# The last group's value products of an attention kernel, cut in two halves of TensorE's rows

## The chip, the cores and the metric

The kernel runs on one core of a Trainium2 chip. The metric is device time in microseconds (us) for one execution. The kernel before took 712.67 us, the median of three runs (710.23, 712.67 and 715.25).

## What is computed

The reference is one Flamingo-style block on 2048 tokens of width 256 (float32):

```
x = x + tanh(g_xattn) * cross_attention(layernorm(x), context)   # 16 heads of 16, 1601 keys
x = x + tanh(g_ffn)   * ffn(layernorm(x))                        # 704 hidden, 8-bit rounding
```

The attention softmaxes 2048 x 1601 scores for each of 16 heads, multiplies them with the values, and projects the result. The second part rounds its input, its weights and its hidden layer to 8 bits, with one scale for the whole input; that scale needs the maximum over all tokens, so nothing of it can start before the attention is complete for every token.

## The kernel before

**Tiling.** Queries are cut into 4 blocks of 512, heads into 4 groups of 4. A pair of block and head group is called a group here and has a number n from 0 to 15. Keys are cut into 13 tiles of 128, kt from 0 to 12 (the last has 65 keys). A score tile is one head, one key tile and 512 queries; there are 52 to a group and 832 in all, and tile i of group n is numbered from 52 n.

**A key tile's work.** TensorE forms four score tiles (`score_tile`, L762): 64 rows of the array each, heads alternating between rows 0 to 63 and rows 64 to 127. ScalarE takes the exponential of each from PSUM into `probs` (L621). TensorE multiplies the four with the values (`product`, L773): the weights are 128 keys x 32 columns (16 of values, 16 of ones, which give the softmax's sums), one head to each of the array's four column strips, in float32, so that each call is two weight loads and two matmuls. The sum over the key tiles builds up in PSUM bank 3 (`SCR`).

**Order.** Each engine has an instruction stream written out by hand. In groups 0 to 13 and the first part of 14, TensorE also computes score maxima for later groups (L746). These are done when group 14 is half through. From there on (`if n >= NB * NG - 2`) each key tile is: four scores, the product of a key tile that was scored earlier, and on some key tiles an extra piece of later work (`EXTRA`): "o", the output projection of finished tokens (L829), after key tiles 7, 9 and 11 of group 14 and 0, 2 and 4 of group 15; "w", transposes of 8-bit weights (L837, L844), after key tiles 5 to 10 of group 15; "d" (L824) after 11; "p" (L818) after 12. When group 15 begins, ten tiles of it have been scored, so that the four scores ahead of its product 0 are tiles 790 to 793, and the two ahead of product 10 are the last (830 and 831).

**PSUM banks.** Scores go to banks 0, 1 and 2 in turn until the maxima are done; from tile `LATE` (762) on to a ring of five, `RING` = 0, 1, 2, 6, 7. A score tile waits until the exponential has read the tile that had its bank before (`tile_before`), which in the ring is the one five back. Banks 4 and 5 serve the extras.

**End of the attention.** ScalarE copies bank 3 to `U` (`output_out`, L612). For groups 0 to 14 this copy stands in ScalarE's stream ahead of the tenth exponential of the next group (for group 14 between tiles 788 and 789). For group 15 VectorE then transposes (L1159), takes reciprocals (L1161), transposes back (L1164) and multiplies (L1167). TensorE meanwhile runs L818, then the last projection L885, which waits for that multiplication; VectorE adds it to x (L1073), and the statistics, the input's scale and the feed-forward part follow. Between L885 and the first transposes of the feed-forward part, TensorE runs matmuls whose results nobody reads (L725).

Of the kernel before, what the change touches and what calls it, by code (L numbers as in the profile page):

```python
# [22 lines left out]
ALU = mybir.AluOpType  # L23
# [6 lines left out]
P = 128  # L30
# [11 lines left out]
NB = NQ // QB  # L42
GH = 4
NG = HEADS // GH
KT = -(-NK // P)
KLAST = NK - (KT - 1) * P
TERMS = 3
HALF = 64
# [9 lines left out]
PRING = 4  # L58
# [8 lines left out]
QT = QB // P  # L67
# [12 lines left out]
TILE0 = GH * KT  # L80
# [3 lines left out]
MXR, EXR, SCR = 2, 2, 3  # L84
# [33 lines left out]
WHOLE = 8  # L118
LATE = AHEAD + TILE0 * (NB * NG - 2) + sum(SCORED[:WHOLE])
RING = [0, 1, 2, 6, 7]  # L120


def score_bank(i):

    return i % SCR if i < LATE else RING[(i - LATE) % len(RING)]


def tile_before(i):

    return max([k for k in range(max(i - 8, 0), i) if score_bank(k) == score_bank(i)], default=None)  # L130


def rows(kt):
    return P if kt < KT - 1 else KLAST


def irows(i):
    return P if i < IT - 1 else ILAST


def build(nc, x, ctxT, WqT, WkT, WvT, WoP, bq, bk, bv, bo, wg, wu, wd, g_x, g_f, clip_x, clip_d, out):
    with ExitStack() as ctx:
# [12 lines left out]
        V = sb("V", [P, KT, HEADS, 2 * HD])  # L155
        probs = sb("probs", [P, PRING, GH, QB])
# [16 lines left out]
        U = sb("U", [P, 2, QB])  # L173
# [20 lines left out]
        PS = ctx.enter_context(nc.psum_tensor("PS", [P, 8, 512], F32))  # L194
# [57 lines left out]
        scores, exp_done, probs_free = (sem("scores"), sem("exp_done"), sem("probs_free"))  # L252
# [312 lines left out]
        def _(act):  # L565
# [48 lines left out]
            def exp_tile(i):  # L614

                n, kt, j = i // TILE0, i % TILE0 // GH, i % GH
                r = rows(kt)
                if j == 0:
                    act.wait_ge(probs_free, i // GH + 1)
                act.wait_ge(scores, i + 1)  # L620
                act.activation(probs[0:r, (i // GH) % PRING, j, :], PS[0:r, score_bank(i), :], ACT.Exp, scale=SCALE).then_inc(exp_done, 1)  # L621
# [65 lines left out]
        def _(pe):  # L687
# [62 lines left out]
            def score_tile(i):  # L750

                n, kt, j = i // TILE0, i % TILE0 // GH, i % GH
                g = n % NG
                if kt == 0 and j == 0:
                    pe.wait_ge(shift_in, 32 * n + 32)
                r = rows(kt)
                r0, p = HALF * (j % 2), j // 2
                if tile_before(i) is not None:
                    pe.wait_ge(exp_done, tile_before(i) + 1)
                elif i >= LATE:  # L760
                    pe.wait_ge(mx_reduced, NCH * NB * NG + MXR)
                pe.matmul(PS[0:r, score_bank(i), :], KR[r0:r0 + HALF, PAIRS * g + p, P * kt:P * kt + r], QR[r0:r0 + HALF, g, p, :],  # L762
                          start=True, stop=True).then_inc(scores, 1)

            def product(n, kt, q0, q1):

                g = n % NG
                r = rows(kt)
                if kt == 0 and q0 == 0:
                    pe.wait_ge(u_ready, n + 1)  # L770
                pe.wait_ge(exp_done, GH * (KT * n + kt) + GH)
                for j in range(GH):
                    mm = pe.matmul(PS[32 * j:32 * j + 32, SCR, P * q0:P * q1], V[0:r, kt, GH * g + j, :],  # L773
                                   probs[0:r, (KT * n + kt) % PRING, j, P * q0:P * q1],
                                   start=(kt == 0 and q0 == 0), stop=(kt == KT - 1), skip_group_check=True)
                if q1 == QT:
                    mm.then_inc(probs_free, 1)

            def visit(n, first, count):

                while count:
                    kt, q0 = first // QT, first % QT
                    q1 = min(QT, q0 + count)
                    product(n, kt, q0, q1)
                    first, count = first + q1 - q0, count - q1 + q0
# [95 lines left out]
            for j in range(2):  # L881
                bank = PS[:, 4 + (LASTP + j) % EXR, :]
                for u in range(2):
                    q = 2 * j + u
                    mm = pe.matmul(bank[:, D * u:D * u + D], OdT[:, 1, P * q:P * q + P], wo_sb[:, 3, :], start=False, stop=(u == 1),  # L885
                                   skip_group_check=True)
# [15 lines left out]
            for k in range(NB * IT):  # L902
                n, i = k // IT, k % IT
                r = irows(i)
# [11 lines left out]
                for w in range(2):  # L916
                    for a in range(HALVES):
                        mm = pe.matmul(PS[0:r, 2 * (k % 4) + w, :], wT[:, w, a, P * i:P * i + r], xqT[:, a, QB * n:QB * n + QB], start=(a == 0), stop=(a == 1))  # L918
# [7 lines left out]
            for t in range(TOK):  # L926
# [3 lines left out]
                for i in range(IT):  # L930
                    r = irows(i)
                    mm = pe.matmul(PS[:, t % 6, 0:D], hq[0:r, i, P * t:P * t + P], wdT[0:r, i, :], start=(i == 0), stop=(i == IT - 1))  # L932
# [4 lines left out]
        def _(dve):  # L937
            chained = [0]

            def link(ins):  # L940

                chained[0] += 1
                ins.then_inc(stat_ch, 1)
                dve.wait_ge(stat_ch, chained[0])
# [211 lines left out]
                body(b, b == NB - 1)  # L1156
            n = NB * NG - 1
            dve.wait_ge(u_ready, n + 2)
            dve.transpose(UT[:, :], U[:, n % 2, :]).then_inc(u_ch, 1)  # L1159
            dve.wait_ge(u_ch, 1)  # L1160
            dve.reciprocal(rs[:, :], UT[:, HD:QB:32]).then_inc(u_ch, 1)  # L1161
# [67 lines left out]
            for k in range(NB * IT + BACK):  # L1229
                if k < NB * IT and k not in POOLED:  # L1230
                    n, i = k // IT, k % IT
                    r = irows(i)
# [3 lines left out]
                if k >= BACK:  # L1236
                    q = k - BACK
                    n, i = q // IT, q % IT
                    r = irows(i)
# [94 lines left out]
```

## Time and profile before

| | us |
|---|---|
| median of three runs | 712.67 |
| lowest, highest run | 710.23, 715.25 |
| the profiled execution | 709.4 |
| its span, first to last instruction | 707.4 |
| TensorE matmuls busy in it | 672.8 |
| VectorE, ScalarE, GpSimd busy in it | 609.0, 521.4, 132.4 |

In the rows, PE is TensorE's matmuls and PEld its weight loads, DVE VectorE, ACT ScalarE, POOL GpSimd, SP the engine that issues most DMAs. L773 is line 773 of the kernel. Times in the views of time are from the start of the span. A matmul's duration includes its way through the array, so that matmuls overlap; the distance between starts tells how long each holds the array.

### The profile page before, as it was taken

The numbers are of one execution on the slowest core, as the hardware profiler recorded it, in microseconds if no ns is written. First come the engines' busy times: TensorE is split into PE (matmuls) and PEld (weight loads), VectorE is DVE, ScalarE is ACT, GpSimd is POOL, SyncE is SP. The second block draws the span as 40 slices with busy tenths as digits, with TensorE's granted clock in tenths as the row PEclk, the third lists the DMA queues.
The fourth block names the chain that finished last, engine by engine and source line by source line (L and its number), as shares of the span: only waits on it lengthen the run. The fifth ranks groups of instructions, "written<-read, shape, count | busy, mean of one in ns | idle before, by whom it ended". The sixth has DMA issues, their size and how long they took to land.

```text
span 707.4 us, 14161 instructions
## 1 busy us (share of the span) xinstructions
PE 672.8 (95%) x5711; PEld 332.6 (47%) x5714; DVE 609.0 (86%) x762; ACT 521.4 (74%) x974; POOL 132.4 (19%) x120
## 2 busy tenths in 40 slices
PE   5958999999999999999999999999999999998987
PEld 4823454444444444444444444444444444448474
DVE  5658787999999999999999999999999995688787
ACT  1414328888888888888888888888878887774965
POOL 9913284000000000000000000000000004200845
PEclk7979998999999999999999999999999999999998
DMA  9694349201010101010010101010000002000003
GB/s 256 172 138 153 105 134 138 65 9 33 10 33 11 25 10 33 11 25 18 25 34 10 32 12 26 10 34 11 25 13 8 11 3 59 3 7 1 1 1 119
DMA packets 27259, 32.28 MB, mean 46 GB/s; under 512 B 11997, under 2 KB 18910, under 8 KB 27194
## 3 DMA queue, kind: packets, MB, share of 16 engines
q1 hardware_dynamic: 26122, 29.02, 18.0%
q0 software_dynamic: 560, 2.16, 1.1%
q8 instruction: 44, 0.72, 0.4%
q10 hardware_dynamic: 512, 0.20, 0.2%
q14 instruction: 21, 0.17, 0.1%
HBM read 20.37 MB, written 10.08 MB: 43 GB/s over the span
## 4 chain that ended last, share of the span: by engine, by line
PE 71%; DVE 14%; ACT 7%; issue 4%; DMA 3%; SPq 0%; DVEq 0%; ACTq 0%
PE PS L773 25%; PE PS L762 19%; PE PS L746 15%; DVE mx L1006 6%; ACT probs L621 3%; PE PS L712 3%; PE PS L829 2%; PE PS L725 1%; DVE nparts L1023 1%; DMA KS<-k_scr 1%; PE PS L718 1%; ACT V L660 1%; DVE xn L963 1%; ACT U L612 1%; PE PS L698 1%
## 5 line engine op out<-in xcount | busy, mean ns | idle before, releaser
L621 ACT ACTIVATE probs<-PS 128x512 f32<-128x512 f32 (+1 forms) x832 | 435.2, 601 | 83.5 <-PE PS L762 78.3
L1006 DVE TENSOR_REDUCE mx<-PS 128x2 f32<-128x1024 f32 x384 | 449.8, 1220 | 37.2 <-PE PS L746 28.0
L762 PE MATMUL PS<-QS,KS 64*128 64x512 f32 (+1 forms) x832 | 236.3, 438 | 4.5 <-ACT probs L621 4.0
L773 PE MATMUL PS<-probs,V 128*32 128x384 f32 (+5 forms) x3056 | 235.3, 407 | 0.0
L746 PE MATMUL PS<-KS,QS 62*128 62x512 f32 (+1 forms) x1024 | 190.2, 399 | 13.3 <-DMA KS<-k_scr 7.3
L746 PEld LDWEIGHTS PS<-KS,QS 62*128 62x128 f32 x1024 | 90.8, 187 | 116.6 <-issue 65.3
L762 PEld LDWEIGHTS PS<-QS,KS 64*128 64x128 f32 (+1 forms) x832 | 101.2, 182 | 93.1 <-ACT probs L621 75.2
L773 PEld LDWEIGHTS PS<-probs,V 128*32 128x32 f32 (+1 forms) x3056 | 69.7, 108 | 94.1 <-issue 74.7
L536 POOL TENSOR_TENSOR big<-U,R 128x512 f32<-128x512 f32 x15 | 19.3, 1286 | 459.8 <-DMA R<-r_scr 459.8
L725 PE MATMUL PS<-ident 128*128 128x128 f32 x316 | 38.4, 285 | 1.8 <-POOL ident L464 1.8
L725 PEld LDWEIGHTS PS<-ident 128*128 128x128 f32 x316 | 37.9, 201 | 2.6 <-POOL ident L464 1.8
L1009 DVE TENSOR_REDUCE mx<-PS 128x8 f32<-128x528 f32 x32 | 21.8, 681 | 14.7 <-PE PS L746 14.7
L604 ACT ACTIVATE probs<-PS,bq_sb 128x512 fp32r<-128x512 f32 x8 | 5.5, 688 | 30.2 <-PE PS L712 30.2
L918 PE MATMUL PS<-probs,QSf 128*128 128x512 bf16 (+1 forms) x93 | 21.8, 380 | 2.3 <-ACT probs L643 1.3
L552 POOL TENSOR_TENSOR KSf<-V 128x512 f32<-128x512 f32 x15 | 18.8, 1274 | 11.9 <-ACT V L662 11.9
L484 POOL TENSOR_TENSOR probs<-probs 128x512 f32<-128x512 f32 (+2 forms) x11 | 13.0, 1182 | 39.3 <-ACT probs L605 39.3
L1073 DVE SCALAR_TENSOR_TENSOR x_sb<-PS,scal,x_sb 128x512 f32<-128x512 f32 x8 | 6.0, 751 | 15.6 <-PE PS L829 14.4
L712 PE MATMUL PS<-big,probs 128*128 128x512 f32 x32 | 18.9, 720 | 0.0
L932 PE MATMUL PS<-QSf,big 128*128 128x256 bf16 x96 | 15.4, 295 | 1.9 <-DVE big L1264 1.9
L660 ACT ACTIVATE V<-PS,winv 128x512 f32<-128x512 f32 (+1 forms) x24 | 16.2, 721 | 0.5 <-PE PS L918 0.5
L918 PEld LDWEIGHTS PS<-probs,QSf 128*128 128x128 bf16 (+1 forms) x96 | 8.7, 100 | 14.3 <-issue 3.1
L963 DVE TENSOR_SCALAR xn<-x_sb,mv,rstd 128x256 f32<-128x256 f32 x16 | 15.2, 1009 | 0.1
(152 smaller groups left out, 401.4 us busy)
## 6 DMA issues: line engine op xcount, KB each, us to landing
KS<-k_scr SPq DMA_DIRECT2D x24, 200.1 KB, 10.3
q_scr<-probs SPq DMA_DIRECT2D x16, 256.0 KB
QS<-q_scr SPq DMA_DIRECT2D x32, 128.0 KB, 2.9
k_scr<-probs SPq DMA_DIRECT2D x6, 400.0 KB
x_sb<-in_x SPq DMA_DIRECT2D x4, 512.0 KB, 10.7
QS<-q_scr SPq DMA_DIRECT2D x32, 64.0 KB, 2.2
out<-xn SPq DMA_DIRECT2D x16, 128.0 KB, 1.7
R<-r_scr SPq DMA_DIRECT2D x60, 32.0 KB, 1.9
```

Source lines behind the costliest of these rows:

```text
L536: pool.tensor_tensor(dst, U[:, n % 2, :], R[:, :], ALU.mult).then_inc(u_free, 1)
L621: act.activation(probs[0:r, (i // GH) % PRING, j, :], PS[0:r, score_bank(i), :], ACT.Exp, scale=SCALE).then_inc(exp_done, 1)
L660: act.activation(silu[0:r, k % 4, :], PS[0:r, 2 * (k % 4), :], ACT.Silu, scale=winv[0:r, 0, i:i + 1]).then_inc(silu_ready, 1)
L712: mm = pe.matmul(dst[:, :], wq_sb[:, a, P * m:P * m + P], xnT[:, a, QB * c:QB * c + QB], start=(a == 0), stop=(a == 1))
L725: pe.matmul(PS[:, bank, 0:P], ident[:, :], ident[:, :], start=True, stop=True)
L746: mm = pe.matmul(PS[:, bank + e, k * w:k * w + w], QR[r0:r0 + SHIFT, g, p, P * t:P * t + P], KR[r0:r0 + SHIFT, PAIRS * g + p, n0:n0 + w], ...
L762: pe.matmul(PS[0:r, score_bank(i), :], KR[r0:r0 + HALF, PAIRS * g + p, P * kt:P * kt + r], QR[r0:r0 + HALF, g, p, :], start=True, stop=Tru ...
L773: mm = pe.matmul(PS[32 * j:32 * j + 32, SCR, P * q0:P * q1], V[0:r, kt, GH * g + j, :], probs[0:r, (KT * n + kt) % PRING, j, P * q0:P * q1 ...
L918: mm = pe.matmul(PS[0:r, 2 * (k % 4) + w, :], wT[:, w, a, P * i:P * i + r], xqT[:, a, QB * n:QB * n + QB], start=(a == 0), stop=(a == 1))
L963: dve.tensor_scalar(xn[:, t, :], x_sb[:, t, :], mv[:, t, 0:1], rstd[:, t:t + 1], ALU.subtract, ALU.mult).then_inc(xn_ready, 1)
L1006: dve.tensor_reduce(top[:, p, :, t], PS[:, bank:bank + 2, :], AX.X, ALU.max).then_inc(mx_reduced, 1)
L1009: dve.tensor_reduce(top[:, p, :, :], src, AX.X, ALU.max).then_inc(mx_reduced, 1)
```

## The change

In group 15 alone, each product is issued in eight parts in place of four: for each head, keys 0 to 63 (rows 0 to 63 of the array) add up in bank 3 and keys 64 to 127 (rows 64 to 127) in bank 6 (`UPPER`). In the last key tile, which has 65 keys, the first part has 64 rows and the second has one. Bank 6 leaves the ring of the scores at tile `FEWER` = 776, so that from there on the ring is 0, 1, 2, 7. At the end VectorE adds bank 6 to `U` before the first transpose.

```
 RING = [0, 1, 2, 6, 7]
+LASTG = NB * NG - 1
+UPPER = 6
+FEWER = TILE0 * LASTG - 4
+RING_LAST = [0, 1, 2, 7]

 def score_bank(i):

+    if i >= FEWER:
+        return RING_LAST[(i - FEWER) % len(RING_LAST)]
     return i % SCR if i < LATE else RING[(i - LATE) % len(RING)]
...
                 pe.wait_ge(exp_done, GH * (KT * n + kt) + GH)
+                if n == LASTG:
+                    for j in range(GH):
+                        for h, (k0, k1) in enumerate(((0, HALF), (HALF, r))):
+                            mm = pe.matmul(PS[32 * j:32 * j + 32, (SCR, UPPER)[h], P * q0:P * q1], V[k0:k1, kt, GH * g + j, :],
+                                           probs[k0:k1, (KT * n + kt) % PRING, j, P * q0:P * q1],
+                                           start=(kt == 0 and q0 == 0), stop=(kt == KT - 1), skip_group_check=True)
+                    if q1 == QT:
+                        mm.then_inc(probs_free, 1)
+                    return
                 for j in range(GH):
...
             n = NB * NG - 1
             dve.wait_ge(u_ready, n + 2)
+            link(dve.tensor_tensor(U[:, n % 2, :], U[:, n % 2, :], PS[:, UPPER, :], ALU.add))
             dve.transpose(UT[:, :], U[:, n % 2, :]).then_inc(u_ch, 1)
```

`link` lets VectorE wait for the addition before its next instruction.

## Rows read from the trace of the kernel before

**Rows 1.** The page, chain that ended last: shares by engine, then by line.

```profile
PE 71%; DVE 14%; ACT 7%; issue 4%; DMA 3%; SPq 0%; DVEq 0%; ACTq 0%
```

**Rows 2.** Chain of waits, group 15 and after: start us, us, what.

```profile
604.69 1.06 PE PS L773 x8
605.75 1.92 PE PS L829 x8
607.67 0.67 PE PS L762 x4
608.34 1.00 PE PS L773 x8
609.34 0.93 PE PS L762 x4
...
620.36 0.52 PE PS L837 x6
620.88 0.55 PE PS L762 x4
621.42 0.99 PE PS L773 x8
...
632.60 1.00 PE PS L773 x8
633.60 3.65 PE PS L818 x16
637.25 1.73 PE PS L885 x8
```

**Rows 3.** Timeline around products 11 and 12: start us, us, engine, line, shapes, count.

```profile
630.89 0.64 PE L773 MATMUL PS<-probs,V 128*32 128x512 f32 x4
631.35 0.61 PE L773 MATMUL PS<-probs,V 128*32 128x512 f32 x4
632.10 0.50 PE L824 MATMUL PS<-QSf 128*128 128x128 f32 x3
632.33 0.28 PE L824 MATMUL PS<-QSf 128*128 128x128 f32 x1
632.53 0.16 PEld L773 LDWEIGHTS PS<-probs,V 65*32 65x32 f32 x8
632.53 1.07 PE L773 MATMUL PS<-probs,V 65*32 65x512 f32 x8
```

**Rows 4.** Timeline, scores, exponentials and product around key tile 1 of group 15.

```profile
607.61 0.50 PE L762 MATMUL PS<-QS,KS 64*128 64x512 f32 x2
607.94 0.40 PE L762 MATMUL PS<-QS,KS 64*128 64x512 f32 x2
608.14 2.07 ACT L621 ACTIVATE probs<-PS 128x512 f32<-128x512 f32 x4 [1.06 <-PE PS L762]
608.27 0.62 PE L773 MATMUL PS<-probs,V 128*32 128x512 f32 x1
608.27 0.64 PE L773 MATMUL PS<-probs,V 128*32 128x512 f32 x4
609.77 0.18 PEld L762 LDWEIGHTS PS<-QS,KS 64*128 64x128 f32 x1 [0.20 <-ACT probs L621]
```

**Rows 5.** Timeline, start of group 15 (U of group 14 on ScalarE).

```profile
603.54 0.61 ACT L621 ACTIVATE probs<-PS 128x512 f32<-128x512 f32 x1
604.01 0.62 ACT L612 ACTIVATE U<-PS 128x512 f32<-128x512 f32 x1
604.20 0.18 PEld L762 LDWEIGHTS PS<-QS,KS 64*128 64x128 f32 x1 [0.21 <-ACT probs L621]
604.49 2.59 ACT L621 ACTIVATE probs<-PS 128x512 f32<-128x512 f32 x5
604.68 0.16 PEld L773 LDWEIGHTS PS<-probs,V 128*32 128x32 f32 x8 [0.31 <-ACT U L612]
```

**Rows 6.** Timeline, key tile 6 of group 15: the last exponential scored before, and the scores.

```profile
620.61 0.62 ACT L621 ACTIVATE probs<-PS 128x512 f32<-128x512 f32 x1
620.68 0.31 PEld L762 LDWEIGHTS PS<-QS,KS 64*128 64x128 f32 x4
```

**Rows 7.** Timeline, a change between weights of 128 and of 64 rows, late in the kernel.

```profile
688.28 0.70 PE L932 MATMUL PS<-QSf,big 128*128 128x256 bf16 x3
688.48 0.65 PEld L932 LDWEIGHTS PS<-QSf,big 64*128 64x128 bf16 x5 [0.21 <-issue]
```

**Rows 8.** Timeline, the end of the attention.

```profile
633.66 0.60 ACT L612 ACTIVATE U<-PS 128x512 f32<-128x512 f32 x1 [3.14 <-PE PS L773]
634.29 0.71 DVE L1159 STREAM_TRANSPOSE UT<-U 128x512 f32<-128x512 f32 x1
635.04 0.25 DVE L1161 RECIPROCAL rs<-UT 128x16 f32<-128x16 f32 x1
636.07 0.69 DVE L1167 TENSOR_TENSOR big<-U,R 128x512 f32<-128x512 f32 x1
636.87 1.70 PEld L885 LDWEIGHTS PS<-wo_sb,big 128*128 128x128 f32 x8
```

**Rows 9.** The page, costliest groups: VectorE's reading of a whole PSUM bank.

```profile
L1073 DVE SCALAR_TENSOR_TENSOR x_sb<-PS,scal,x_sb 128x512 f32<-128x512 f32 x8 | 6.0, 751 | 15.6 <-PE PS L829 14.4
```

**Rows 10.** Busy time and clock (PEclk) by stretch, us from the span's start.

```profile
36.00:54.00 18.00, 10.69 (x33) 4.70 (x31) 9.94 (x18) 2.35 (x4) 2.69 (x5) 0.72 1.03 136
605.00:634.00 29.00, 29.00 (x208) 12.19 (x201) 21.02 (x62) 21.83 (x44) 5.70 (x5) 1.00 0.02 6
```

## The prediction, made before the changed kernel ran

> **What bounds the kernel now.** I read the page's chain first: TensorE holds 71% of it [rows 1]. The change touches only the last group, so I then read the chain of waits there [rows 2]. From 604.69 to 637.25 us it is TensorE without a break: scores, product, extra, over and over. Anything that lengthens this stretch lengthens the kernel, because the feed-forward part cannot start before the last token is complete. The third view, the timeline by instruction, shows what is inside a product. Four matmuls start within 0.02 us of each other (0.64 against 0.62 us for one [rows 4]), one on each column strip; four more start 0.46 us after the first four, and what follows comes 1.0 us after the first [rows 2, 3]. So the column strips do run together, and a product of 512 queries costs 1.0 us. With 65 keys instead of 128 it costs 1.07 against 1.06 us [rows 2, 3]: the time follows the columns that stream, not the rows that are filled. Score tiles show that two row halves run together as well: they start in pairs, 0.33 us apart from pair to pair [rows 4].
>
> **What the change removes.** Nothing that streams. Every part still streams 512 columns twice. What it could remove is the pause between scores and product. A part of a product holds the array for 0.43 us (0.46 less a short weight load [rows 3]), with two passes over its 512 columns; a score tile makes one pass, so I estimate 0.21 us for it. The second pair starts at 607.94 and the product at 608.27 [rows 4], which leaves about 0.11 us empty. Is that due to the change in the number of rows (64 to 128) or of columns (128 to 32)? Rows 3 answer it: L824 and the product behind it both use the full height, only the columns change from 128 to 32; L824's matmuls start 0.11 us apart, the last at 632.33, and the product comes at 632.53, not 632.44. The gap of 0.09 us is there without any change of rows. A change of rows alone costs as much: 0.20 us from 688.28 to 688.48, where 0.11 is the distance otherwise [rows 7]. Scores of 64 x 128 and parts of 64 x 32 still differ in columns, so I give the change no gain here: 0 us. The bound on the other side is 0.13 us for each of the 11 products that follow scores (pause and the product's weight load), 1.4 us.
>
> **What it adds, step by step.**
>
> 1. Eight parts in place of four. Three further starts cost 0.02 us [rows 4], four more 0.03 us. Twelve products: **+0.3 us**.
>
> 2. The ring of five banks becomes one of four, so a score waits for the exponential four back, not five. The second score batch of two without an extra between them meets this wait already: its fourth score loads weights at 609.77, just after the third exponential of the batch before (starts 608.14, then every 0.49 us by 2.07 us for four, of which the last takes 0.60) [rows 4]. Now it must await the fourth: +0.49 us, and TensorE's stream is in order, so the product behind it is late by as much. There are five such batches from tile 776 on: ahead of products 9 and 11 of group 14, and 0, 2 and 4 of group 15. At product 0 the copy of U stands between the two exponentials [rows 5], so the fourth score (604.20 now) waits until 604.49 + 0.61 + 0.05 = 605.15, +0.95; of this 0.05 is lost anyway, since the product waited for U until 604.68. Sum 4 x 0.49 + 0.9 = **+2.9 us**. In key tiles 6 to 10 the period is 2.06 us (0.52 + 0.55 + 0.99 [rows 2]) against 4 x 0.49 = 1.96 on ScalarE. The last exponential of a batch ends at 620.61 + 0.62 = 621.23 [rows 6]; the fourth score would be loaded after 621.28, stream until 621.60, and now ends at about 621.25: +0.35. ScalarE then waits for the delayed scores, which gives the next batch its slack back; so every second of these batches pays, two in all: **+0.7 us**.
>
> 3. The last product, of 65 keys. Its parts are of 64 rows and of one row, in turn. The program lays a weight of one row on a strip of 32 rows, so the array's shape would change eight times within the product. The trace has no 32-row shape. Lower bound: the parts run together all the same, 1.02 us. Upper bound: each change waits until the array is empty, as every change of shape in rows 3 and 7 does. Then each part runs by itself, and a part alone takes what a product takes now, pause included, less the 0.02 us over which four start: 0.98 us [rows 2, 4]. Eight of them are 7.8 us in place of 1.0. I take the upper one, since the rows nearest to it, changes of shape between instructions that stand side by side, all pay. **+6.8 us** on the path: U's copy waits for the last part.
>
> 4. VectorE's addition. Its nearest rows are 0.69 us (both operands in SBUF [rows 8]) and 0.75 us (one in PSUM [rows 9]); the wait of `link` adds 0.04, as from 634.29 + 0.71 to 635.04 [rows 8]. I take 0.79. L818 covers VectorE's chain today by a little: the multiplication ends at 636.76, and L885 loads weights at 636.87 [rows 8], behind L818 and without idle time. That cover is 0.1 us, so **+0.7 us**; nothing else is late, since ScalarE's copy keeps its length and bank 6 is free from tile 775 on.
>
> Sum: 0.3 + 2.9 + 0.7 + 6.8 + 0.7 = **+11.4 us**. The profiled execution took 709.4 us, which becomes 720.8. The median before was 712.67, 3.3 above that execution; on it the forecast is **724.1 us**.
>
> The Trainium skill, "TensorEngine Tiling (Array Packing)", Key Properties and Tiling Modes, says that changing the tiling mode, not just the tile, drains TensorE, and lists 64x128, 64x32 and 32x32 as separate modes. By that rule step 3 costs its upper bound, and the pause after the scores stays; the rows on 128x128 to 128x32 agree, no row here shows 64x32 to 32x32. The Trainium skill, "TensorE: Matmul & The Clock Gate", Part 3, says instead that tiles in different rows overlap, loads included; by it alone step 3 would be 1.02 us and the sum 4.6.
>
> **Rivals.**
>
> A. *The one-row parts run beside the others.* The two shapes lie on different rows (0 to 63, 64 to 95), and all the changes that the rows show are between shapes that share cells of the array. Step 3 falls to 0: +4.6 us, **717.3**. Against it stands only that no change of shape in the trace is free. This also holds the case in which only some changes wait.
>
> B. *The halves don't run together.* A tile of 64x32 beside seven others is nowhere in the trace; rows show four columns or two row halves. If the second half waits for the first, twelve products gain 0.85 us each: 10.2 more on the +11.4, less perhaps 1 us of ring waits that it covers: **about 733**. The score pairs speak against it.
>
> C. *Not slower.* Half the rows might halve the float32 work: the second four matmuls of a product would vanish, 1.0 to 0.57 us. Of the gain, the products that stand before a score batch waiting on ScalarE lose theirs (step 2), and key tiles 6 to 9 cannot go below ScalarE's 2.0 us; what is left is 0.43 for products 0, 4, 5, 10, 11, 12 and little else, 2.8 us. With a last product that isn't serial: 4.6 - 2.8, **714.5**, no change by what can be told here. It decides only if a part takes under 0.3 us a stream; the row of 65 keys, as long as that of 128, is against it.
>
> D. *The clock.* The grant is 1.00 in this stretch with TensorE always busy, and was 0.72 where it was busy for 10.69 of 18 us [rows 10]. In a serial last product most of the array is idle. If the grant halves half way through it and comes back within L818, 3.5 us of streams double there and some 1.5 in L818: **about 729**.
>
> **Chances.** Forecast 0.60 (720 to 727, from the bounds of steps 1, 2 and 4 and the median's own spread); A 0.25; B 0.05; C 0.03; D 0.07. A measurement of this kernel can tell about 1%, 7 us, from no change. Slower by more than that: forecast, B and D, 0.72, less 0.04 in which step 3 is only half paid, 0.68. Within 1%: A, C and that remainder, 0.30. Faster: 0.02. The range takes in A's lower side and part of D: 715.5 to 729, which leaves out B, some of C and of D.
>
> **What would show each step.** Starts of L773's product in group 15: eight in 0.05 us, then eight 0.46 us later (step 1; eight and eight 0.85 apart would be B). The idle time ahead of the fourth score of batches 9, 11, 0, 2, 4 (step 2). The length of the product with weights of 64 x 32 and 1 x 32: 7.8 or 1.0 us (step 3 against A). An addition of 0.75 us on VectorE ahead of the first transpose, and idle TensorE between L818 and L885 (step 4). The clock's digits in that slice (D). The prediction is wrong if the last product is short, or if the pause between scores and product is gone.

## The result and the profile after

The changed kernel took 725.85 us, the median of four runs (722.37 to 733.63), against 713.96 for the kernel before; the ratio is 1.0156, with an interval of 1.0083 to 1.0228. Timed again later beside other kernels it took 730.59 us (six runs, 728.40 to 731.49) against 711.45, a ratio of 1.0253 (1.0219 to 1.0287). Slower, by 11 to 18 us; both intervals lie above 1, the first reaches from under to over 1.02 and the second lies above it. The first ratio leaves out the run of 733.63 us as a slow one, though its mean granted clock of TensorE, 0.963, is that of the six runs of the second comparison (0.963 to 0.967), so that ratio may be a little low.

Its profiled execution took 727.29 us with a span of 725.5, 18.1 more than before. The chain of waits shows where. Below it runs from the score batch ahead of product 1 of group 15 to the end of the attention; the columns are start, us, what. It answers to [rows 2]; L768 is now the scores, L781 the products of group 15, L833 and L900 the two projections.

```profile
614.17 0.66 PE PS L768 x4
614.83 1.02 PE PS L781 x16
615.85 1.40 PE PS L768 x4
617.25 1.02 PE PS L781 x16
...
628.41 0.88 PE PS L768 x4
...
640.31 0.64 PE PS L839 x4
640.95 9.39 PE PS L781 x16
650.34 5.33 PE PS L833 x16
655.67 1.73 PE PS L900 x8
```

The lines differ from before in these places. A product takes 1.02 in place of 1.00 us. The batch that waits for an exponential takes 1.40 in place of 0.93, and one batch among the transposes 0.88 in place of 0.55. And the last product takes 9.39 us in place of 1.00, with a projection of 5.33 in place of 3.65 behind it.

The timeline shows the inside of two products. In the first one the eight matmuls of the first pass start nearly together (all eight end 0.66 us after the first starts, against 0.64 us for four of them [rows 4]), and all sixteen fit into one product's time. In the last one the weight loads come in pairs, 0.97 us apart, in turn with 64 rows and with one.

```profile
614.10 0.73 PE L768 MATMUL PS<-QS,KS 64*128 64x512 f32 x4
614.76 0.66 PE L781 MATMUL PS<-probs,V 64*32 64x512 f32 x8
...
640.88 0.13 PEld L781 LDWEIGHTS PS<-probs,V 64*32 64x32 f32 x2
641.85 0.13 PEld L781 LDWEIGHTS PS<-probs,V 1*32 1x32 f32 x2 [0.84 <-issue]
642.82 0.14 PEld L781 LDWEIGHTS PS<-probs,V 64*32 64x32 f32 x2 [0.84 <-issue]
643.80 0.13 PEld L781 LDWEIGHTS PS<-probs,V 1*32 1x32 f32 x2 [0.84 <-issue]
...
646.71 0.13 PEld L781 LDWEIGHTS PS<-probs,V 64*32 64x32 f32 x2 [0.84 <-issue]
648.43 0.17 PEld L781 LDWEIGHTS PS<-probs,V 1*32 1x32 f32 x2 [1.59 <-issue]
650.27 4.99 PEld L833 LDWEIGHTS PS<-wo_sb,big 128*128 128x128 f32 x16 [1.66 <-issue]
```

The scores at 614.10 and the product at 614.76 are 0.66 us apart, as before (607.61 and 608.27 [rows 4]): the pause between them is still there. From 646.71 on the distance is 1.7 to 1.8 us. That is the clock: TensorE's granted clock fell at about 646.9 us and came back at about 653.7. The view of stretches has the columns of [rows 10]; the value behind POOL's is the granted clock (1.00 is 2.4 GHz, 0.50 is 1.2):

```profile
641.00:647.00 6.00, 6.00 (x13) 0.81 (x13) 1.70 (x5) 0.00 (x0) 0.00 (x0) 0.99 0.00 0
647.00:653.60 6.60, 6.60 (x12) 2.88 (x11) 2.45 (x5) 1.88 (x2) 0.00 (x0) 0.50 0.00 0
```

TensorE is busy in all of both stretches by its row. What it did before the clock fell was 5.9 us of one small part of the array at a time.

The end of the attention answers to [rows 8]:

```profile
650.38 0.60 ACT L618 ACTIVATE U<-PS 128x512 f32<-128x512 f32 x1 [11.56 <-PE PS L781]
651.01 0.69 DVE L1174 TENSOR_TENSOR U<-U,PS 128x512 f32<-128x512 f32 x1 [8.31 <-ACT U L618]
653.51 0.69 DVE L1183 TENSOR_TENSOR big<-U,R 128x512 f32<-128x512 f32 x1
655.29 1.70 PEld L900 LDWEIGHTS PS<-wo_sb,big 128*128 128x128 f32 x8
```

The addition stands in VectorE's chain, but L900's weight load follows L833 without idle time: the multiplication was complete at 654.2 and the slow projection ended a microsecond later. The addition costs nothing here.

To compare kernels I divide the chain of each profile at the same places: the scores ahead of product 7 of group 14, the start of the last product, its end, and the first of the unread matmuls (L725 before). All times are us.

| kernel | scores and products | last product | projections | sum | against before |
|---|---|---|---|---|---|
| before | 44.97 | 1.00 | 5.37 | 51.34 | |
| changed | 48.73 | 9.39 | 7.05 | 65.17 | +13.8 |
| changed, second profile | 50.38 | 11.99 | 7.70 | 70.07 | +18.7 |

The 18.1 us between the two spans are thus 13.8 in the stretch that the change touches and 4.6 ahead of it, where the two programs are the same, less 0.3 behind it. That 4.6 is no part of the change: the scores ahead of product 7 of group 14 began anywhere from 587.3 to 592.3 us in profiles of kernels that are the same up to there (588.4 in the second profile of the changed kernel), and 23 runs of the kernel before in one comparison went from 707.86 to 716.20.

### The profile page after: what moved, and what is told of

It reads as the page before. It is cut to its first block, busy times and chain, and to the rows that moved or that the text cites. A ratio compares the mean times of both kernels' runs of the same rounds, so it can differ in the third digit from the quotient of the medians.

```text
span 725.5 us, 14370 instructions
## 1 busy us (share of the span) xinstructions
PE 686.9 (95%) x5815; PEld 335.8 (46%) x5818; DVE 608.7 (84%) x763; ACT 521.1 (72%) x974; POOL 132.5 (18%) x120
## 4 chain that ended last, share of the span: by engine, by line
PE 72%; DVE 11%; ACT 10%; issue 4%; DMA 3%; SPq 0%; ACTq 0%; DVEq 0%
PE PS L788 23%; PE PS L768 19%; PE PS L752 15%; DVE mx L1021 6%; ACT probs L627 4%; PE PS L781 3%; PE PS L718 3%; PE PS L844 2%; DMA KS<-k_scr 1%; PE PS L731 1%; DVE nparts L1038 1%; ACT KSf L672 1%; PE PS L724 1%; ACT V L666 1%; DVE xn L978 1%
## 5 line engine op out<-in xcount | busy, mean ns | idle before, releaser
L768 PE MATMUL PS<-QS,KS 64*128 64x512 f32 (+1 forms) x832 | 239.4, 438 | 5.1 <-ACT probs L627 4.6
L788 PE MATMUL PS<-probs,V 128*32 128x128 f32 (+5 forms) x2952 | 222.0, 401 | 0.0
L768 PEld LDWEIGHTS PS<-QS,KS 64*128 64x128 f32 (+1 forms) x832 | 101.9, 182 | 96.7 <-ACT probs L627 79.5
L788 PEld LDWEIGHTS PS<-probs,V 128*32 128x32 f32 (+1 forms) x2952 | 67.8, 109 | 90.5 <-issue 72.8
L781 PE MATMUL PS<-probs,V 64*32 64x512 f32 x208 | 22.5, 609 | 0.0
L718 PE MATMUL PS<-big,probs 128*128 128x512 f32 x32 | 22.2, 834 | 0.0
L558 POOL TENSOR_TENSOR KSf<-V 128x512 f32<-128x512 f32 x15 | 18.8, 1270 | 11.9 <-ACT V L668 11.9
L618 ACT ACTIVATE U<-PS 128x512 f32<-128x512 f32 x16 | 9.9, 618 | 11.6 <-PE PS L781 11.6
```

Source lines behind the costliest of these rows:

```text
L718: mm = pe.matmul(dst[:, :], wq_sb[:, a, P * m:P * m + P], xnT[:, a, QB * c:QB * c + QB], start=(a == 0), stop=(a == 1))
L781: mm = pe.matmul(PS[32 * j:32 * j + 32, (SCR, UPPER)[h], P * q0:P * q1], V[k0:k1, kt, GH * g + j, :], probs[k0:k1, (KT * n + kt) % PRING, ...
```

## Experiments

Where a difference in microseconds stands beside a ratio, it is the ratio's; the interval of the ratio is in brackets. Each comparison had its own runs of the kernel before, with medians of 711.23 to 711.45.

### The ring of four banks alone

```
 (kernel before)
+FEWER = TILE0 * (NB * NG - 1) - 4
+RING_LAST = [0, 1, 2, 7]
 def score_bank(i):
+    if i >= FEWER:
+        return RING_LAST[(i - FEWER) % len(RING_LAST)]
```

> The kernel before with the ring of four banks from tile 776 on and nothing else. My theory: the fourth score of the batches ahead of products 9, 11, 0, 2 and 4 waits for one exponential more, 0.47 us each (0.9 at product 0), and two of the batches 6 to 10 lose 0.35 us: from the scores ahead of product 8 of group 14 to the start of the last product 3.6 us more than before (44.3), total +3.6 us. Rival: the waits come from the eight parts (their later end delays what follows), the ring costs nothing: 0 us, and the fourth scores wait as before.

Measured: ratio 1.0051 (1.0013 to 1.0090), +3.6 us. From the scores ahead of product 7 of group 14 to the last product the chain took 48.53 us, 3.56 more than before. The fourth scores wait where it was expected, 0.48 or 0.49 us more in four of the five batches and about 0.9 at product 0:

```profile
610.50 1.00 PE PS L777 x8
611.49 1.42 PE PS L766 x4
612.91 1.00 PE PS L777 x8
...
624.00 0.89 PE PS L766 x4
624.89 0.99 PE PS L777 x8
625.89 0.52 PE PS L841 x6
626.40 0.54 PE PS L766 x3
...
628.48 0.88 PE PS L766 x4
```

1.42 against 0.93 [rows 2] is one exponential. Among the transposes two batches pay 0.35 (0.89, 0.54, 0.88, and 0.55 for the next). The bank that the change takes from the scores accounts for nearly all that it costs ahead of the last product. The rival falls.

### The last key tile not cut

```
 (changed kernel)
-for h, (k0, k1) in enumerate(((0, HALF), (HALF, r))):
+for h, (k0, k1) in enumerate(((0, HALF), (HALF, r)) if kt < KT - 1 else ((0, r),)):
...
```

The rest of the edit moves the end of bank 6's sum (`stop`) to the last product that adds to it.

> The changed kernel, but the last key tile's product is not cut (four parts of 65 rows into bank 3). My theory: the cut of 64 rows and one row made the array change its shape eight times, so the last product takes 1.0 us again in place of 9.4, the clock stays at 1.00 through it and through the projection behind it (3.65 us in place of 5.33), and VectorE's addition, which the slow projection covered, shows as 0.6 to 0.7 us of idle TensorE ahead of the last projection. Total: +4.6 us against before, about 9 us faster than the changed kernel. Rival on the clock: it fell by chance or by the 64-row shapes, and falls here too (projection again above 5 us).

Measured: 715.96 us, ratio 1.0066 (1.0029 to 1.0102), +4.7 us. The last product took 1.00 us and the clock stayed up. Now the addition shows:

```profile
639.45 0.69 DVE L1174 TENSOR_TENSOR U<-U,PS 128x512 f32<-128x512 f32 x1
641.95 0.69 DVE L1183 TENSOR_TENSOR big<-U,R 128x512 f32<-128x512 f32 x1
642.70 1.59 PEld L900 LDWEIGHTS PS<-wo_sb,big 128*128 128x128 f32 x8 [0.69 <-DVE big L1183]
642.70 1.99 PE L900 MATMUL PS<-wo_sb,big 128*128 128x256 f32 x8 [0.29 <-DVE big L1183]
```

L900 waits for VectorE. The two projections took 5.91 us in place of 5.37: +0.54. Scores and products took 48.77, of which 0.2 more than the ring alone (48.53) for the starts of eight parts. So twelve products cut in halves bring nothing, and the one cut into 64 rows and one row makes the difference between +4.7 and +11 to +18.

### The last product's parts in other orders

```
 (changed kernel)
-for j in range(GH):
-    for h, (k0, k1) in enumerate(((0, HALF), (HALF, r))):
+two = ((0, HALF), (HALF, r))
+order = [(j, h) for j in range(GH) for h in range(2)]
+if kt == KT - 1:
+    order = [(j, h) for h in range(2) for j in range(GH)]                            # first variant, by half
+    order = [(j, h) for j0 in (0, 2) for h in range(2) for j in (j0, j0 + 1)]        # second variant, by pairs
+for j, h in order:
+    for k0, k1 in (two[h],):
```

> The changed kernel with the last product's eight parts in another order: the four of 64 rows, then the four of one row. My theory (each change of shape waits for an empty array, parts of one shape run together): two runs of 0.98 us, 2.0 us for the product, full clock, total +5.6 us against before. Rival (a part of one row can't run beside another): 0.98 + 4 x 0.97 = 4.9 us for the product, total +8.5.

Measured: 718.87 us, ratio 1.0081 (1.0048 to 1.0114), +5.8 us. The product took 2.03 us and the clock stayed at 1.00:

```profile
640.38 0.64 PE PS L843 x4
641.02 2.03 PE PS L785 x16
...
646.95 1.99 PE PS L904 x8
```

The same eight parts, with the same operands and columns, take 2.03 us in this order, and in the other 0.97 us each one after another, which is 7.8 us at full clock. Parts of one row do run beside each other; the rival falls.

> The changed kernel with the last product's parts in the order 64-row parts of heads 0 and 1, one-row parts of 0 and 1, then the same for heads 2 and 3: half as many changes of shape. My theory: four runs of 0.98 us, 3.9 us for the product, total +7.5 us against before, a little more if the clock falls. Rival (one-row parts run alone): 2 x 0.98 + 4 x 0.97 = 5.8 us.

Measured: 722.56 us, ratio 1.0138 (1.0081 to 1.0195), +9.8 us (11.2 between the medians), more than either theory gave. The profile shows the clock again:

```profile
638.96 4.74 PE PS L785 x16
643.70 6.16 PE PS L837 x16
649.86 1.73 PE PS L904 x8
```

The product is 0.8 us over the 3.9 of four runs, and the projection 2.5 over its 3.65. In the stretch from 638.90 to 643.70 the granted clock was 0.81 and from 643.70 to 650.00 it was 0.60. It fell at about 641.9, after three microseconds of thin work, here two small parts at a time, and came back at about 648.7. In this profile, as in the second one of the changed kernel, it had also fallen once before: 0.2 us into product 0, which follows the longest wait for an exponential, in which TensorE was idle for 0.4 to 0.5 us. The changed kernel's second profile:

```profile
607.70:611.10 3.40, 3.40 (x21) 1.74 (x6) 0.00 (x0) 1.13 (x3) 0.00 (x0) 0.50 0.03 3
...
641.80:655.50 13.70, 13.70 (x21) 4.57 (x20) 3.30 (x7) 1.88 (x2) 0.00 (x0) 0.50 0.00 0
```

The first stretch costs 1.65 us (scores and products 50.38 in place of 48.73), in product 0 and the projection behind it. The second covers most of the last product, 11.99 us, and all of the projection, 5.97.

### Filling the array between the heads

```
 (changed kernel)
 for j in range(GH):
+    if kt == KT - 1 and j:
+        keep_warm(FILL, 7)        # FILL = 4 calls of 128x128, nobody reads them
```

> The changed kernel with four full-size matmul calls that nobody reads (0.9 us) between the heads of the last product, three times. My theory: the granted clock fell because the array was nearly idle in the serial parts; with the filling it stays at 1.00, so the product lasts 7.8 + 2.7 + 0.3 = 10.8 us, the projection behind it 3.65 us in place of 5.33. Rival (the clock falls for another reason, such as the changes of shape themselves): a stretch at half clock again and the projection above 5 us.

One execution: 723.29 us. The last product with its fillings took 11.06 us (636.04 to 647.10), at full clock throughout, as the last line, of the view of stretches, shows:

```profile
635.98 2.01 PE L784 MATMUL PS<-probs,V 64*32 64x512 f32 x4
637.92 1.16 PE L732 MATMUL PS<-ident 128*128 128x128 f32 x8
639.01 2.01 PE L784 MATMUL PS<-probs,V 64*32 64x512 f32 x4
...
647.01 3.72 PE L836 MATMUL PS<-wo_sb,big 128*128 128x256 f32 x16
...
635.90:647.00 11.10, 11.10 (x42) 3.97 (x40) 1.71 (x5) 0.00 (x0) 0.00 (x0) 1.00 0.00 0
```

There are even more changes of shape here than in the changed kernel, and the clock did not fall. What is different is that 1.1 us of full-size work comes after every 1.9 us. So the changes of shape alone do not lower the clock. That the long stretch of thin work does is the reading that fits all profiles here: the clock fell in the last product in the three where this work ran on without a break (two of the changed kernel, one by pairs), and in none where the product took 1 to 2 us or was filled. The filling itself was tried in one execution only. The filling costs 3.3 us, and saved about as much as the clock took in the changed kernel's first profile: the sum of the stretch is 65.67, against 65.17 there and 70.07 in the second.

### The addition alone

```
 (kernel before)
+link(dve.tensor_tensor(UT[:, :], U[:, n % 2, :], PS[:, 6, :], ALU.add))
 dve.transpose(UT[:, :], U[:, n % 2, :]).then_inc(u_ch, 1)
```

> The kernel before with one VectorE addition of U and a PSUM bank ahead of the first transpose (its result is overwritten by that transpose). My theory: 0.69 us and 0.03 of semaphore, of which the projection L818 covers 0.1 to 0.2, so the last projection starts 0.5 to 0.6 us later behind it and TensorE is idle ahead of it: +0.6 us. Rival (VectorE's chain has its slack elsewhere, so that the addition is hidden as in the changed kernel): 0 us and no idle time.

Measured: ratio 1.0024 (0.9993 to 1.0055), which doesn't tell it from 0. The profile does: from the start of L818 to the unread matmuls 5.92 us in place of 5.37, +0.55, and L885 waits for VectorE (`[0.29 <-DVE big L1168]` on its first matmul).

```profile
638.76 0.69 DVE L1159 TENSOR_TENSOR UT<-U,PS 128x512 f32<-128x512 f32 x1
639.48 0.71 DVE L1160 STREAM_TRANSPOSE UT<-U 128x512 f32<-128x512 f32 x1
```

The addition holds VectorE's chain for 0.72 us, of which L818 thus covers 0.17.

### What a change of shape waits for

```
 (kernel before, behind the last projection, in place of 44 unread calls)
+def shape(bank, r0, nr, c0, nc):
+    pe.matmul(PS[c0:c0 + nc, bank, 0:P], ident[r0:r0 + nr, 0:nc], ident[r0:r0 + nr, :], start=True, stop=True)
+for one, two in (((0, 0, 64, 0, 32), (6, 64, 64, 64, 32)),     # bank, first row, rows, first column, columns
+                 ((0, 0, 64, 0, 32), (6, 64, 32, 64, 32)),
+                 ((0, 0, 64, 0, 32), (6, 64, 64, 64, 64)),
+                 ((0, 0, 32, 0, 32), (6, 64, 32, 64, 32))):
+    keep_warm(8, 7)
+    for _ in range(4):
+        shape(*one)
+        shape(*two)
+keep_warm(8, 7)
```

> The kernel before; in place of the matmuls that nobody reads behind the last projection, four trains of eight small matmul calls (128 columns, two matmuls a call, 0.11 us each at full clock), two kinds in turn, on different rows and different columns of the array, so that no two share a cell: (a) 64x32 and 64x32; (b) 64x32 and 32x32; (c) 64x32 and 64x64; (d) 32x32 and 32x32. My theory (a change of shape waits for the whole array, whichever cells it uses): a and d run in pairs, eight calls in 0.9 to 1.0 us; b and c one after another with a pause, 8 x 0.34 = 2.7 us. Rival (only a smaller height or shared cells wait): c runs in pairs as well, 0.9 us.

One execution. The trains in the timeline, in order, each behind eight full-size calls (L725); a row's last matmul includes its way through the array, so the time of a train is the distance to the next row's start:

```profile
641.08 1.06 PE L900 MATMUL PS<-ident 64*32 64x128 f32 x16
642.07 2.05 PE L725 MATMUL PS<-ident 128*128 128x128 f32 x16
644.05 2.72 PE L900 MATMUL PS<-ident 64*32 64x128 f32 x16
646.71 2.05 PE L725 MATMUL PS<-ident 128*128 128x128 f32 x16
648.69 2.84 PE L900 MATMUL PS<-ident 64*32 64x128 f32 x16
651.45 2.05 PE L725 MATMUL PS<-ident 128*128 128x128 f32 x16
653.43 1.06 PE L900 MATMUL PS<-ident 32*32 32x128 f32 x16
654.43 2.05 PE L725 MATMUL PS<-ident 128*128 128x128 f32 x16
```

Eight full-size calls, which can only run one after another, take 1.98 us (642.07 to 644.05), 0.25 a call. One shape in pairs: 0.99 us (a) and 1.00 us (d), half of that. Two shapes in turn: 2.66 us (b, heights 64 and 32) and 2.76 us (c, widths 32 and 64), although the two kinds share neither a row nor a column of the array. That is 0.33 and 0.345 a call: no two overlap, and if a small call alone takes what a full-size one takes, each change costs 0.09 to 0.10 us on top. So both a change of height and one of width wait for the call before, whichever cells it uses. The rival falls. The Trainium skill, "TensorEngine Tiling (Array Packing)", Key Properties, has the rule that changing the tiling mode drains TensorE while a change of tile does not; these trains agree, at 0.33 us a call against 0.125.

### More banks for the scores

If four banks cost 3.6 us against five, six should win something over the kernel before. The extras have two banks of which they seldom need the second.

```
 (kernel before)
-RING = [0, 1, 2, 6, 7]
+RING = [0, 1, 2, 5, 6, 7]
+def extra_bank(e):
+    return 4 if e <= LASTP else 5
...
```

> The kernel before with a ring of six banks: the extras use bank 4 alone until the last two, bank 5 joins the scores. My theory: the wait for the exponential five back goes, so the five batches that take 0.93 us take 0.67; the scores ahead of product 0 still wait for U. 5 x 0.26 = 1.3 us less, unless an extra now waits for VectorE to read bank 4 (the three projections ahead of the transposes are the nearest). Rival (ScalarE's total work bounds this stretch, the ring's length does not matter once it is five): 0 us.

Measured: 710.30 us, ratio 0.9988 (0.9959 to 1.0018). From the scores ahead of product 7 of group 14 to the last product the chain took 44.29 in place of 44.97, -0.68, half of the 1.3 expected. The batches ahead of products 9 and 11 of group 14 and 2 and 4 of group 15 do take 0.67 us, which is 1.0; the one ahead of product 0 wins nothing, since that product waits for U; and 0.3 is given back where I had not put it, among the transposes, which with one bank wait for VectorE's copy of the one before (2.8 us in all, 1.7 in the kernel before):

```profile
PEld PS L842 <- DVE QSf L1121: 2.8, 3, 1.2
```

So the last variant gives bank 5 back ahead of them:

```
+RING_SIX = [0, 1, 2, 5, 6, 7]
+FIVE = TILE0 * (NB * NG - 1) + 30
 def score_bank(i):
+    if LATE <= i < FIVE:
+        return RING_SIX[(i - LATE) % 6]
...
```

The rest of the edit gives the extras bank 4 alone up to the first transpose and both banks after it.

> The kernel before with a ring of six banks up to tile 809 and the ring of five after it, when the extras have both their banks again. My theory: the four batches of scores ahead of products 9 and 11 of group 14 and 2 and 4 of group 15 take 0.67 us in place of 0.93, product 0 starts about when it did, and the key tiles of the weight transposes keep their period of 2.06 us, since no transpose waits for VectorE: from the scores ahead of product 7 of group 14 to the projection L818 1.0 us less than before (45.97), total -1.0 us, which the repeats will hardly tell from 0. Rival (what is won is given back in the transposes, as with six banks throughout): -0.7 us or less.

Measured: 711.36 us against 711.45, ratio 0.9992 (0.9964 to 1.0020). By the chain it is 43.97 in place of 44.97, the 1.0 us less that was expected. The measured times show no difference. It is the shortest of the kernels here in this stretch, by one profile, and the gain is of a size that only a profile shows.

### The changed kernel again

> The changed kernel once more, for the size of the whole. My sum of the stretches that the first profile showed: ring and starts +3.8, last product +8.4 with 1.6 of it from the clock, projection at half clock +1.7, addition hidden under it: +13.9 us against before. In a run in which the clock does not fall: +3.8, +6.8, and 0.6 for the addition, +11.2. Rival (the clock's fall is a chance event, in few runs): a median near +11 and last products of 7.8 us in the profile.

Measured: +18 us (1.0253), its profile +18.7 in the stretch. Both profiles of the changed kernel show the clock's fall, and the lowest of these six runs was 728.40, so it was no rare event here. It also fell earlier than in the first profile (after 3.0 us of the last product, not 5.9), stayed down for 13.7 us, not 6.8, and had fallen once more in product 0. My sum for the case with a fall, +13.9, was too low for what this comparison met.

## Why the prediction was right, and where it was not

It said 724.1 us, 715.5 to 729, slower; the measurement on which it stands was 725.85. The second measurement, 730.59, lies outside that range. Step by step:

1. **Eight starts in place of four, +0.3.** Right: 1.02 against 1.00 us a product, and nothing gained between scores and product.

2. **The ring of four, +2.9 and +0.7.** Right in size and place: 3.56 us for the ring alone, 0.48 or 0.49 in four batches, about 0.9 at product 0, two of 0.35 among the transposes.

3. **The last product, +6.8.** Right in its mechanism and, at full clock, in its size: 0.97 us a part against the 0.98 that I took, eight in turn. Filled so that the clock stays, a head takes 1.94. Rival A, which held that shapes on different rows do not disturb each other, is refuted both by the order of the parts (2.03 against 7.8 us) and by the trains. With it falls the total of +4.6 that the prediction gives beside its own for tiles in different rows that overlap (1.02 us for this product).

4. **The addition, +0.7.** Alone it was 0.55: the addition held the chain for 0.72 and not 0.79 us, and the cover under L818 was 0.17 and not 0.1. In the changed kernel the term is 0 at full length: its cover was not gone but grown, since L818 runs at half clock there. I had named L818 as the cover and priced it at full clock.

5. **The clock, rival D at 0.07.** This is the step that failed. I gave the fall a small chance, as an addition to a serial product; it happened in both profiles of the changed kernel and in the variant with half as many changes. In the first profile it cost 1.6 us in the last product and 1.7 in the projection, in the second 4.2, 2.3, and 1.65 in product 0 and behind it. Rival D's price, 5.0 us, lies between the two sums, 3.3 and 8.2; it was its chance that I had wrong. A kernel that I forecast to run one part after another for 7.8 us I should also have forecast at half clock for a part of it: the row I had, 0.72 with TensorE busy for 10.69 of 18 us [rows 10], was one of idle time and not of thin work, and I took "busy" as what keeps the clock.

That the first comparison came out so near the +11.4 of the sum (+11.9 between the medians, +11.1 by the ratio) is in part luck. The sum lacks the clock's part and counts an addition that cost nothing, and in the one execution of that comparison that was profiled the stretch took 13.8 us more, in the second profile 18.7. The clock in the other runs is known only as a mean. Rivals B and C are refuted by the eight parts that start at 614.76 and the 1.02 us of the product.

Open: why the fall lasts 6.8 us in one execution and 13.7 in another, and why the clock fell in product 0 in two of the seven profiles with a ring of four, all of which have the wait ahead of it. No run here was made to tell that.

## What to carry to other kernels

Before cutting a matmul into more parts of the array, ask whether less will have to stream; here every part still streamed 512 columns twice, and twelve products cut in halves won nothing. When a cut leaves a remainder, look at its shape: the one-row part was another shape than the part of 64 rows, and taking turns between the two made TensorE serial (2.03 us with the parts sorted by shape, 7.8 in turn). And price what a new buffer takes from its neighbours: one bank of five for the scores cost 3.6 us, more than the 1.4 us at which the prediction bounded what the cut could win.

## What the runs showed of the hardware

- A change of the array's shape, in height or in width, waits for the call before, even where the two shapes share no row and no column: calls of 128 columns took 0.33 to 0.345 us each in turn, 0.125 in pairs of one shape, and 0.25 at full size.
- The granted clock fell to 1.2 GHz with TensorE's row busy without a gap, after 3.0 and after 5.9 us of one part of 64x32 or less at a time and after 3.0 us of two at a time, and stayed down for 6.8 to 13.7 us. With 1.1 us of full-size matmuls after every 1.9 us of such work it stayed at 2.4 GHz (one execution).
- Eight parts of 64x32 ran together in float32, at 1.02 us for 512 columns, against 1.00 us for four parts of 128x32.
